# A four-layer graph attention kernel: rows turned in the layer's tail, a five-block node stage, logits in the exponentials' buffer

### What is the reference?

```python
# stage 1: equivariant edge messages, summed per node, mixed by four 64x64 weights
msg_ang = alpha * (einsum(s0*a0, w_00_0) + inv_sqrt3*einsum(s1, a1, w_11_0)), ...
x = layernorm(x + segment_sum(msg_ang * msg_rad, dst) / 4)
# stage 2: four attention layers on cosines
for i in range(4):
    h_norm = h * rsqrt(sum(h*h) + 1e-16)
    logits = beta[i] * sum(h_norm[src] * h_norm[dst])
    ex = exp(logits - segment_max(logits, dst)[dst])
    h = relu(segment_sum(ex / (denom[dst] + 1e-16) * h[src], dst))
x = layernorm(x + h)
# stage 3: an MLP with edge sums; stage 4: edge messages and an MLP with a batch norm
```

### Which lines change?

The logits are no longer written over the counts in `L` but into `Ex`, so each pair of chunks waits for the low part of the last window's same columns. In layer 0 the logarithms come after the exponentials on ScalarE, the mask after the finished window on VectorE, and on the queue the store and the next load after both turning transfers; the logits no longer wait for the store. The head's block is gone: head and main part are one block, and in layers 0 to 2 the tail scales and turns most window pairs of the next layer; layers 1 to 3 turn two or three pairs late. The node stage turns five blocks of 128 of its sums directly, with padded weights in place of VectorE's arranging, and takes its norm in groups of five windows. GpSimd makes 7 rounds of transfers with the nodes where it made 10.

```diff
-WITH_NODES = 10
+WITH_NODES = 7
+HEAD_PAIRS = [list(range(NPAIRS)), [5, 6, 12], [11, 12], [11, 12]]
...
 # node stage, TensorE
-                    for c in range(4):
-                        last = nc.tensor.transpose(ps[:, k, c * P:(c + 1) * P], stage[:, k, c * P:(c + 1) * P],
-                                                   self.ident[:])
+                    for c in range(5):
+                        last = nc.tensor.transpose(turn_ps(w)[:, c * P:(c + 1) * P],
+                                                   ACC[:, w * ACW + c * P:w * ACW + (c + 1) * P], self.ident[:])
...
 # queue
                 def window_part(w, k, ahead=True):
-                    if ahead:
+                    if ahead and layer:
                         load_counts(w + 3, 1 - k)
                     turn_high(w + 1, 1 - k)
                     load_edges(w + 1, 1 - k)
                     turn_low(w + 1, 1 - k)
-                    if ahead:
-                        store_logs(w + 3, 1 - k)
+                    if layer == 0 and w + 2 < W:
+                        store_logs(w + 2, k)
+                    if ahead and layer == 0:
+                        load_counts(w + 3, 1 - k)
...
 # TensorE, first window of a layer, chunk c
+                            if c == 4 and layer:
+                                for j in range(len(late)):
+                                    head(j)
...
 # ScalarE
-                    wait_pos(act, e_low, w)
-                    nc.scalar.activation(Ex[:], L[:, k, :], ACT.Exp, bias=neg[:, k:k + 1],
+                    nc.scalar.activation(Ex[:], Ex[:], ACT.Exp, bias=neg[:, k:k + 1],
...
                 def window_part(w, k, ahead=True):
...
+                    totals(w, k)
+                    if not ahead and spans:
+                        next_norms()
+                    exps(w + 2, k)
+                    high(w + 2, k)
                     if ahead:
                         logs_ahead(w + 3, 1 - k)
-                    totals(w, k)
-                    exps(w + 2, k)
-                    high(w + 2, k)
...
 # VectorE
                     for c in range(NSC):
-                        if ahead and c == NSC - 2:
-                            mask(w + 1, 1 - k)
-                        cols = slice(c * SC, (c + 1) * SC)
+                        if before and c % 2 == 0:
+                            for part in ((0, 1), (2,), (3,), ())[c // 2]:
+                                low(w - 1, 1 - k, part)
+                            dve.wait_ge(e_low, LOWS * (w - 1) + c // 2 + 1)
...
-                        nc.vector.scalar_tensor_tensor(L[:, k, cols], ps[:, c % 4, 0:SC], betas[:, layer:layer + 1],
+                        nc.vector.scalar_tensor_tensor(Ex[:, cols], ps[:, c % 4, 0:SC], betas[:, layer:layer + 1],
                                                        L[:, k, cols], ALU.mult, ALU.add).then_inc(logits, 1)
-                        if c < LOWS and before:
-                            low(w - 1, 1 - k, c)
...
                 def window_part(w, k, ahead=True):
-                    logit(w + 2, k, ahead)
+                    logit(w + 2, k)
                     places_part(w + 1, 1 - k)
                     invert(w + 1, 1 - k)
+                    if not ahead and spans:
+                        next_inverses()
+                        for j in range(len(ahead_pairs))[0:4]:
+                            next_scale(j)
                     finish(w, k)
-
+                    if ahead:
+                        mask(w + 3, 1 - k)
```

More of the change, by code:

```diff
@@ L44 @@
 ORDER = [j // 2 + W // 2 * (j % 2) + j % 2 for j in range(W)]
+NPAIRS = -(-W // 2)
+HEAD_PAIRS = [list(range(NPAIRS)), [5, 6, 12], [11, 12], [11, 12]]
+AHEAD_SPANS = [[], [(0, 10), (14, 24)], [(0, 22)], [(0, 22)]]
+FIRST_CHUNKS = [list(range(8)), [0, 1, 2, 5, 6, 3, 4, 7], list(range(8)), list(range(8))]
+HALVES = 5
+AHEAD = 4
 AGAIN = 4096.0
@@ L732, in layer0_nodes @@
         nc, io, ps = self.nc, self.io, self.ps
[L733 to L736, removed]
+        loaded, scaled, tick = self.sem("b_loaded"), self.sem("b_scaled"), self.sem("b_tick")
+        blank = self.sem("b_blank")
+        turned, moved, mixed, resid = (self.sem("b_" + x) for x in ("turned", "moved", "mixed", "resid"))
+        consts, stats, var_ready, std_ready, inv_ready = (self.sem("b_" + x) for x in (
+            "consts", "stats", "var", "std", "inv"))
         scale = 1.679177 / (math.sqrt(2.0 * MUL) * math.sqrt(64.0) * math.sqrt(16.0))
+        fives = W // 5
         with ExitStack() as ctx:
[L739 to L744, removed]
+            wgt = self.sb(ctx, "wgt", [P, 5, 4, MUL])
+            turn = self.sb(ctx, "turn", [P, 3, ACW])
+            epsc = self.sb(ctx, "b_eps", [P, 1])
+            st, mv = self.sb(ctx, "b_st", [P, W, 6]), self.sb(ctx, "b_mv", [P, W, 2])
+            std = self.sb(ctx, "b_std", [P, W])
+            upper, under = slice(0, MUL), slice(MUL, P)
             block = ctx.enter_context(nc.Block())
@@ L768, in turn_window, with mix @@
                     last.then_inc(turned, 1)
-                def mix_window(w, k):
+                def mix(w):
                     pe.wait_ge(moved, w + 1)
                     wait_pos(pe, resid, w - 1)
-                    for c in range(4):
-                        last = nc.tensor.matmul(ps[:, 2 + k, c * MUL:(c + 1) * MUL], turn[:, k, c * P:(c + 1) * P],
-                                                wgt[:, min(c, 1), :], start=True, stop=True)
-                    last.then_inc(mixed, 1)
@@ L778, in _ @@
[L778 to L780 removed]
+                    for c, lo, hi in ((4, 0, 4), (3, 0, 3), (2, 0, 2), (0, 0, 2), (1, 2, 4)):
+                        last = nc.tensor.matmul(ps[:, 6 + w % 2, lo * MUL:hi * MUL],
+                                                turn[:, w % 3, c * P:(c + 1) * P],
+                                                wgt[:, c, lo:hi, :].rearrange("p c o -> p (c o)"), start=c == 4,
+                                                stop=c == 1)
@@ L782, in _ @@
+                    last.then_inc(mixed, 1)
+                turns(0)
+                turns(1)
+                pe.wait_ge(loaded, 160)
+                pe.wait_ge(scaled, 1)
+                for w in range(W):
+                    if w + 2 < W:
+                        turns(w + 2)
+                    mix(w)
             @block.scalar
             def _(act):
-                act.wait_ge(loaded, 64)
-                nc.scalar.mul(wgt[MUL:P, 0, :], wgt[MUL:P, 0, :], 1.0 / math.sqrt(3.0)).then_inc(scaled, 1)
@@ L796, in _ @@
+                act.wait_ge(consts, 1)
+                act.wait_ge(loaded, 160)
+                nc.scalar.mul(wgt[under, 2:5, 0, :], wgt[under, 2:5, 0, :], 1.0 / math.sqrt(3.0)).then_inc(scaled, 1)
+                for w in range(W):
+                    move(w)
+                    if w >= 8 and w % 5 == 3:
+                        root(w // 5 - 1)
+                root(fives - 1)
             @block.vector
             def _(dve):
[L798 to L809, removed]
@@ new lines, in statistics, with variances, normed @@
+                def statistics(w):
+                    dve.wait_ge(resid, w + 1)
+                    nc.vector.bn_stats(st[:, w, :], self.X[:, w, :]).then_inc(stats, 1)
+                def variances(g):
+                    dve.wait_ge(stats, 5 * g + 5)
+                    for w in range(5 * g, 5 * g + 5):
+                        last = nc.vector.bn_aggr(mv[:, w, :], st[:, w, :])
+                    last.then_inc(var_ready, 1)
+                def normed(g):
+                    five = slice(5 * g, 5 * g + 5)
+                    dve.wait_ge(std_ready, g + 1)
+                    nc.vector.reciprocal(std[:, five], std[:, five]).then_inc(inv_ready, 1)
+                    dve.wait_ge(inv_ready, g + 1)
+                    for w in range(5 * g, 5 * g + 5):
+                        nc.vector.tensor_scalar(self.X[:, w, :], self.X[:, w, :], mv[:, w, 0:1], std[:, w:w + 1],
+                                                ALU.subtract, ALU.mult)
@@ L828, in attention @@
+                for w in range(W):
+                    residual(w)
+                    if w:
+                        statistics(w - 1)
+                    if w and w % 5 == 0:
+                        variances(w // 5 - 1)
+                    if w >= 9 and w % 5 == 4:
+                        normed(w // 5 - 1)
+                statistics(W - 1)
+                variances(fives - 1)
+                normed(fives - 1)
     def attention(self, layer, T, HS, betas, places, ss):
@@ L838, in attention @@
         h_high, h_low = self.sem(n + "hhigh"), self.sem(n + "hlow")
[L839 to L885, removed]
-                dve.wait_ge(inverted, 1)
-                def scale(w, k):
-                    wait_pos(dve, turned, w - 1)
-                    nc.vector.tensor_scalar(hn[:, k, :], window(H, w), norm[:, bass.ds(w, 1)], None,
-                                            ALU.mult).then_inc(scaled, 1)
```

(181 more changed lines are left out.)

84 lines of the change are left out of this document (47 added, 37 removed).

### What did one profiled run look like?

The page is one execution under the profiler, slowest core; times in us unless marked ns, Lnnn a source line. Parts: engine busy times, 40 slices in busy tenths (PEclk is TensorE's granted clock), DMA queues, the critical chain, the costliest instruction groups (busy, mean ns, idle before and its releaser), DMA issues. The chain is left out here.

```text
span 4167.1 us, 71780 instructions
## 1 busy us (share of the span) xinstructions
PE 3348.2 (80%) x19165; PEld 2328.6 (56%) x19165; DVE 2794.7 (67%) x6285; ACT 1758.4 (42%) x3318; POOL 2359.0 (57%) x1869
## 2 busy tenths in 40 slices
PE   2889899875278887789996899958999696877764
PEld 1555555544145554467774677735777454555542
DVE  7556566534367775588895888858888466666644
ACT  2778777751355554333333333323333221222223
POOL 2677777763777773135555355553555515777740
PEclk9999999975588888799997999979999898999997
DMA  9633333341389997399994999939999805555550
GB/s 384 192 80 75 74 80 74 83 36 0 93 204 226 223 221 189 82 215 227 232 233 67 219 230 230 231 62 213 233 230 229 151 6 160 158 158 158 158 84 31
DMA packets 1185256, 649.15 MB, mean 156 GB/s; under 512 B 964818, under 2 KB 1143164, under 8 KB 1181500
## 3 DMA queue, kind: packets, MB, share of 16 engines
q1 hardware_dynamic: 1020268, 516.54, 50.3%
q0 software_dynamic: 164816, 130.66, 18.8%
HBM read 371.08 MB, written 112.07 MB: 116 GB/s over the span
## 5 line engine op out<-in xcount | busy, mean ns | idle before, releaser
L1170 POOL DMA_INDIRECT sums<-l_total,l_place x450 | 742.3, 1650 | 705.0 <-issue 383.3
L1053 PE MATMUL ps<-Thi 128*128 128x400 f16 x1600 | 566.0, 354 | 201.2 <-DVE l_L L1210 170.0
L1072 PE MATMUL ps<-Hhi,l_PThi 128*128 128x256 f16 x2500 | 686.0, 274 | 6.3 <-DMA l_PTlo<-l_elo 6.3
L1072 PE MATMUL ps<-Hlo,l_PThi 128*128 128x256 f16 x2500 | 686.0, 274 | 0.0
L1072 PE MATMUL ps<-Hhi,l_PTlo 128*128 128x256 f16 x2500 | 685.8, 274 | 0.0
L1053 PE MATMUL ps<-Tlo,Thi 128*128 128x400 f16 x1600 | 565.5, 353 | 0.0
L291 POOL DMA_INDIRECT counts<-times,cell x280 | 479.8, 1713 | 151.2 <-issue 78.3
L1053 PE MATMUL ps<-Thi,Tlo 128*128 128x400 f16 x1600 | 563.1, 352 | 0.0
L407 POOL DMA_INDIRECT rows<-in_x_blocks,rec x440 | 423.8, 963 | 230.3 <-issue 116.9
L525 PE MATMUL ps<-prod,oh 128*128 128x512 f32 x880 | 506.6, 659 | 26.2 <-ACT prod L470 14.0
L1210 DVE SCALAR_TENSOR_TENSOR l_L<-ps,betas,l_L 128x400 f32<-128x400 f32 x800 | 479.6, 630 | 63.6 <-DMA l_L<-counts 22.4
(11 more groups left out here) (236 smaller groups left out, 5885.5 us busy)
## 6 DMA issues: line engine op xcount, KB each, us to landing
l_L<-counts SPq DMA_DIRECT2D x100, 1600.0 KB
counts<-zeros SPq DMA_DIRECT2D x25, 1600.0 KB, 9.5
counts<-l_L SPq DMA_DIRECT2D x25, 1600.0 KB, 5.9
l_ids<-in_ids SPq DMA_DIRECT2D x75, 384.0 KB
h_attr<-in_attr SPq DMA_DIRECT2D x220, 128.0 KB
l_attr<-in_attr SPq DMA_DIRECT2D x75, 192.0 KB
sums<-l_total,l_place POOLq DMA_INDIRECT x450
rows<-in_x_blocks,rec POOLq DMA_INDIRECT x440
```

What stands on the lines that cost most here:

```text
L1053: last = nc.tensor.matmul(ps[:, c % 4, 0:SC], T[a][:, t, q], T[b][:, t, cols], start=(t, a, b) == (0, 0, 0), stop=(t, a) == (1, 1))
L1072: last = nc.tensor.matmul(ps[:, 6 + k, 0:D], PT[a][:, k, t, :], HS[b][:, t, :], start=(t, a, b) == (0, 0, 0), stop=(t, a) == (W - 1, 1))
L1170: pool.indirect_dma_start(out=self.io["sums"], out_offset=bass.IndirectOffsetOnAxis(ap=place[:, k, q:q + 1], axis=0), in_=total[:, k, q, : ...
```

### How fast was the old version?

| what | value |
|---|---|
| time of the profiled execution | 4168.8 us |
| its span | 4167.1 us |
| TensorE, VectorE, ScalarE, GpSimd busy | 80%, 67%, 42%, 57% |
| cosines added, one chunk (L1210), mean | 630 ns |
| low part, one quarter (L1259), mean | 985 ns |
| maximum (L1216), mean | 3486 ns |
| exponentials (L1096), mean | 2965 ns |
| high part (L1102), mean | 2860 ns |
| store of logarithms, issue to landing (median) | 5.9 us |
| 960 to 1024 us (node stage): TensorE busy, granted clock | 37.85 us, 0.50 |
| 1760 to 2200 us (layer 1): TensorE busy, granted clock | 421.73 us, 0.98 |
| waits of layer 1, 1780 to 2190 us: TensorE for the chunks that VectorE frees | 15.5 us, 5 times |

### Did it help?

The edit hardly moved the run time (-0.37%).

The changed kernel takes 4153.99 us (median of six runs, 4147.83 to 4157.08) beside 4167.59 us of the kernel before on the same chip (six runs): a ratio of 0.9963, 95% interval 0.9946 to 0.9979. It is a little faster, where 4220 us, slower, was forecast; the time lies inside the forecast's range of 4095 to 4305 us, but on the other side of no change. The profiled execution has a span of 4146.1 us, 21.0 us less than before; the medians differ by 13.6 us.

The account below looks back on a forecast made before the run. Layers 1 to 3 were taken to run near TensorE's limit, layer 0 on a loop of ScalarE, VectorE and transfers; 168 + 35 - 66 - 40 - 45 = 52 us slower gave 4220 us, range 4095 to 4305 us.

Parts of the forecast that it names:

- The handovers: Last finished window to next layer's first logits, 58 us: some 35 us go, 13 come back; 22 us, three times, 66 us.
- the 13 us: Each handover: some 13 us come back, as late pairs queue behind four chunks at the low clock and the tail grows.
- Ahead of layer 0: Node stage and layer 0's head, before its first exponentials: gains of some 45 us and 40 us.
- The head: Layer 0's head start to first exponentials: 100 us becomes an estimated 60 without the second block, with pairs turned; 40 us gained.
- The way to its start: Node stage: loses VectorE's arranging and much of its separate norm, some 45 us gained.
- Layer 0's windows as one serial chain: Layer 0's loop, 22.5 us a window before: one chain holds everything, 29 to 30 us, 168 us lost over 24 windows.
- the forecast's sum of 26 us: Layer 0's chain per window, added up with a table load, before ScalarE's longer wait for the late load.
- Layers 1 to 3: Their loops: first chunk no longer fills VectorE's wait for the high part; about 0.5 us for 75 windows, 35 us lost.
- the forecast's way to a faster kernel: Early load lands in time, layer 0 holds 26 us, layers 1 to 3 stay with TensorE: about 4100 us; faster, chance 0.30.

### Why was the prediction wrong: the losses were seen, the gains were too small?

The main cause of the measured outcome is a near balance: between the layers and ahead of layer 0 the change saves 208 us (102.7 + 105.2), and in the windows it loses 180 us (144.3 in layer 0, 35.6 in layers 1 to 3), with 7 us more lost behind the attention. With layer 0's old order put back alone the span fell from 4146.1 to 4094.1 us; with the old node stage put back alone it rose to 4214.1 us in one run.

- **The handovers, the step that failed most: 66 us forecast, 105 us measured.** The forecast took 35 us off each of the three handovers and gave 13 us back, for pairs of windows turned late behind four chunks at the low clock and for a heavier tail of the layer. The 35 us went (34.4, 35.5 and 35.2 us from the new block's start to the first logits); the 13 us did not come back. The late pairs were done 7.8 us after the block's start: TensorE's products took 0.54 us each for the first 2.6 us and 0.33 us after that. The wait for counts of 7.6 us, which the forecast left out, went too, as the load now runs beside the turning. The tail took nothing: from the last exponentials to the last finished window of layer 1 it is 29.4 us, before 30.25 us. Only the wait for GpSimd at layer 1's end grew, by 6 us. With no rows turned in the tail the gaps grew by only 7 to 11 us each, so the larger part, 23 to 28 us, comes from one block with pairs in four banks; the forecast had credited the tail.
- **Ahead of layer 0: 85 us forecast, 103 us measured.** The head gained 30.5 us of 40 forecast. The way to its start gained 72.2 us of 45 forecast, 3.5 us of them before the node stage. The forecast had counted part of VectorE's removed work: gone are 42.4 us in which TensorE waited for the arranging, and 14.4 us between its last product and the head, where the norm had stood. What it had not counted at all is that TensorE, then busy throughout, would be granted 0.95 of its clock instead of 0.53 and do more products in less busy time (52.4 us instead of 67.9 us). With the old stage put back the span rose by 68 us.
- **Layer 0's windows as one serial chain: right in kind, 24 us too large.** The forecast took 29 to 30 us a window and 168 us in all; the trace has 28.6 us and 144 us. With the load of counts alone issued earlier the windows took 27.0 us on average and 27.3 us when steady, the bare chain, near the forecast's sum of 26 us. What that sum had left out is that TensorE idles for VectorE in each window (8.8 us on average in that run) and comes back at 0.51 to 0.54 us a product instead of 0.33 us, so that VectorE waits some 1.5 us for its last chunks.
- **Layers 1 to 3: 35 us forecast, 35.6 us measured.** With the logits in the exponentials' single buffer the first chunk waits for the low part: from the first low part to the maximum it is 8.07 us, and 7.52 us with the logits back over the counts, where the windows fell from 18.1 to 17.6 to 17.8 us. (75 windows of the forecast's 0.5 us would be 37.5 us.)
- **What layer 0's order costs the kernel: less than its windows' length.** With the old order put back, windows took 20.1 to 23.3 us when free, but the queue waited 191 us for GpSimd's counts (39 us before the change), so the gain was 52 us and not 144 us. Layer 0's first exponentials came 100.1 us earlier than before the change and its last only 10.6 us earlier. The forecast had counted the early start in full; in the changed kernel it did come in full, since there the slower chain and not the counts sets layer 0's end (from 1060 us on its queue waits for no counts).

Added up: the gains were 57 us larger than forecast (39 + 18), the loss in layer 0 was 24 us smaller, and 7 us came behind the attention: 52 - 57 - 24 + 7 = -22, beside the -21.0 us of the spans. The direction failed on the difference of two large sums, and no single step turns it: without the 13 us of each handover the forecast would still have been 13 us slower. That the time lies inside the forecast's range is luck of the same kind: the forecast's way to a faster kernel was layer 0 at 26 us a window with the gains as stated, and layer 0 held 28.6 us with larger gains. The 7 us behind the attention are not explained: 1.2 us lie before the next stage's first instruction, the rest in stages whose code did not change and which take 869.4 to 875.2 us in the seven traces.

### What carries over to other kernels?

When a change shortens heads and lengthens loops, time each window of both traces by one instruction that occurs once in it; the net alone hides that two parts of this change (the order in layer 0 and the shared logits buffer) each cost tens of microseconds (52.0 us came back with the old order, and 47.5 us with the logits back over the counts, 28.6 us of these in the windows). Before deferring work "to the end" of a loop body, follow its result to the next iteration: logarithms placed behind the exponentials were needed by the mask in front of the next logits, and so joined the chain. And before counting an earlier start as a gain, look for the producer that runs on at its own pace: here, with the old order and so the shorter loop, GpSimd's counts left 10.6 us of an early start of 100.1 us at layer 0's end.

### What did the runs show of the hardware?

- The node stage issued more products after the change, 375 instructions of TensorE instead of 300, in less busy time, 52.4 us instead of 67.9 us. TensorE was granted 0.95 of its clock from 917 to 965 us, where it was busy for 47.24 of 48 us, and 0.53 from 905 to 1024 us before, where it waited 23 times for VectorE.
- A transfer queue that waits for data holds up transfers behind it whose own data are ready: with layer 0's old order put back, a turning transfer whose data were ready at 1395.84 us was issued at 1407.84 us, behind a load of counts that had waited until 1406.84 us.
- A block's end can belong to the slowest helper. VectorE's last instruction of layer 1 started at 2246.48 us, GpSimd's last transfer at 2259.97 us, and the next block began at 2267.14 us.
- Switching ScalarE's function table cost the table load alone, 1.28 us: with the load of counts issued earlier the high part ended at 1405.75 us, the table load ran from 1405.77 us, and the logarithms started at 1407.06 us.
